# One rotation table, reordered first blocks, and turned scores from masked keys

## Chip, cores and metric

The kernel runs on the 8 NeuronCores of one Trainium2 chip, each core on 4 of the 32 sequences, with no exchange between cores. The time is the device time of the slowest core in microseconds; the shown time is a median of executions. Engines: TensorE (PE; weight loads are listed apart as PEld), VectorE (DVE), ScalarE (ACT), GpSimd (POOL), SyncE (SP). DMAs are issued from the queues of SP and ACT.

## The reference

Two layers on x of shape (32, 128, 128), each with cross attention to a context of the same shape and a feed-forward part:

```
x = x + xattn0(layernorm(x), ctx)          # 16 heads of 8, rotary positions, softmax(q k / sqrt(8)) v, Wo
x = x + moe(layernorm(x))                  # 8 experts, 128 -> 256 -> 128, top 2, relu
x = x + xattn1(layernorm(x), ctx)          # same shape, biases, keys limited to the 65 positions up to the query
x = x + bitlinear_ffn(layernorm(x))        # 128 -> 512 -> 128, ternary weights, 8-bit activations, gelu
```

All four parts are computed in full, in float32 except where values are exact in bfloat16.

## The kernel before

One core holds its 4 sequences in SBUF from start to end. A unit u is a layer and a sequence: u = 0..3 are layer 0, u = 4..7 layer 1. There are no loops at run time and no planner: each engine has one instruction stream, written out by hand as a list of calls (PE's begins at L940, ACT's at L1132, DVE's at L1442, POOL's at L583), and semaphores between them. PSUM's eight banks are given out by a fixed table (BANKS, L59), which every PE step consults for what it has to wait for (`held_before`).

**Input.** The inputs are gathered into packs, one DMA each (PACKS, L89). SP issues a, b, d, f, g, i and then the biases (`block.sync`, L419); ACT issues c, e, h, j (`second_queue`, L970). Pack a has sequence 0 and the identity, b the context, key weights and key rotation table of the first block, c the query weights, query rotation table, the head mask `hmask` and `pick`, d sequence and context 1, e sequences and contexts 2 and 3.

**Attention of one unit.** POOL and DVE normalise x; PE turns it (`turn_xn`), ACT copies it out. PE projects queries (`project_q`) and keys (`project_k`, for runs of sequences numbered j) twice, once with partner columns, and DVE multiplies by cosine and sine tables and adds (`rotate_q`, `rotated_q`, `rotate_k`, `rotated_k`). The query table carries the factor 8**-0.5. The 128 columns of Q or K are 16 heads of 8. A row group of 32 rows of the array holds 4 heads, so the heads of a group are told apart by a mask: K4[u] holds the keys four times, each with one head of four kept (`mask_keys` on POOL, `mask_keys_act` on ACT for units 0 and 1), and Q4 holds the queries likewise (`mask_queries` on POOL, L485, four buffers).

`scores(u)` (L721) has Q stationary and K4 moving, gives scores with queries on partitions, and DVE takes the maximum (`maxima`, L1235). `scores_turned(u)` computes them again with keys on partitions: for layer 1 first the window mask (L749), then K stationary and Q4 moving, 4 matmuls of 512 columns, one for each row group (L753), then the negated maxima by way of `pick` (L761, 16 small matmuls in bfloat16). ACT takes the exponential (`exps`, L1044) and PE multiplies by the values (`weighted`, L780).

**Order around the change.** PE begins with filler matmuls on a constant tile (`keep_warm`, L608, 28 of 512 columns in all), between which stand turn_xn(0), project_k(0), project_q(0), project_k(1), scores(0). POOL's list has mask_queries(0) to (7) between its other duties: `norm_eps` (L462) and `inverse_std` (L471), the gate of the experts (`gate_gap`, `gate_weights`, `gate_picks`), `with_bo`, and the rounding of the ternary weights (`ternary_round`, `ternary_low`, `ternary_high`, L539). Experts run between about 37 and 75 us (L869 first layer, L884 second).

Of the kernel before, what the change touches and what calls it, by code (L numbers as in the profile page):

```python
# [10 lines left out]
ALU = mybir.AluOpType  # L11
# [21 lines left out]
ROWS = 4  # L33
# [57 lines left out]
    "b": (("ctx0", S), ("wk0", 2 * D), ("ropek0", 2 * 128)),  # L91
    "c": (("wq0", 2 * D), ("ropeq0", 2 * 128), ("hmask", PER_ROW), ("pick", PER_ROW)),
# [6 lines left out]
    "j": (("wk1", 2 * D), ("wq1", 2 * D), ("wv1", D), ("rope1", 4 * 128), ("mask", ROWS * 2 * 64), ("bq", 2), ("bk", 2),  # L99
# [5 lines left out]
def build(nc, t, out):  # L105
    ctx = ExitStack()
    with ctx:
        def sb(name, shape, dt=F32):
            return ctx.enter_context(nc.sbuf_tensor(name, shape, dt))
# [13 lines left out]
        def split(name, n):  # L123
            return packed(name).rearrange("p (a d) -> p a d", a=n)
# [4 lines left out]
        rope_q = [split("ropeq0", 2), split("rope1", 4)[:, 0:2, :]]  # L129
        rope_k = [split("ropek0", 2), split("rope1", 4)[:, 2:4, :]]  # L130
# [47 lines left out]
        Q4 = [sb(f"Qmasked{i}", [128, PER_ROW, 128]) for i in range(4)]  # L178
# [90 lines left out]
        q4_ready = sem("q4_ready")  # L269
# [159 lines left out]

        @block.gpsimd  # L430
        def _(pool):
# [53 lines left out]
            def mask_queries(u):  # L485
                if unseen(pool, loaded["c"], 16):
                    pool.wait_ge(loaded["c"], 16)
                if unseen(pool, q_ready, u + 1):
                    pool.wait_ge(q_ready, u + 1)
                if unseen(pool, st_ps, PAIRS * (u - 3)):  # L490
                    pool.wait_ge(st_ps, PAIRS * (u - 3))
                pool.tensor_tensor(Q4[u % 4][:, :, :], Q[u][:, :].unsqueeze(1).broadcast_to([128, PER_ROW, 128]),  # L492
                                   hmask.unsqueeze(2).broadcast_to([128, PER_ROW, 128]), ALU.mult
                                   ).then_inc(q4_ready, 1)

            def rotate_k1(j):
                L, first, n = KEYS[j]
                if unseen(pool, k_biased, layer1_run(j) + 1):
                    pool.wait_ge(k_biased, layer1_run(j) + 1)
                pool.tensor_tensor(ktmp[j][:, :, :].rearrange("p a (b t) -> p a b t", b=n),  # L500
                                   kbias[j][:, :, :].rearrange("p a (b t) -> p a b t", b=n),
                                   rope_k[L].unsqueeze(2).broadcast_to([128, 2, n, 128]), ALU.mult
                                   ).then_inc(k_turning, 1)
# [81 lines left out]
            spread_pick(); mask_queries(0); mask_queries(1); mask_keys(2); norm_eps(0, 3); mask_keys(3)  # L585
            inverse_std(0, 3); rotate_k1(3); mask_queries(2); mask_queries(3); constants(5); norm_eps(1, 0)
# [12 lines left out]
        def _(pe):  # L599
# [340 lines left out]
            keep_warm(10, "xn", 0); turn_xn(0); keep_warm(8, "k", 0); project_k(0); project_q(0); keep_warm(6, "xn", 2); project_k(1)  # L940
            scores(0); keep_warm(3, "xn", 2); turn_xn(1); project_k(2); keep_warm(1, "xn", 2); turn_xn(2)
# [27 lines left out]
        def _(act):  # L969
            def second_queue():  # L970
                for p in "cehj":
                    act.dma_start(packs[p][:, :], t[f"pack_{p}"]).then_inc(loaded[p], 16)
# [159 lines left out]
            first_table(); second_queue(); xnT_out(0); mask_keys_act(0); xnT_out(1); mask_keys_act(1); xnT_out(2)  # L1132
# [22 lines left out]
        def _(dve):  # L1155
# [41 lines left out]
            def rotate_k(j):  # L1197
# [3 lines left out]
                if unseen(dve, loaded["bj"[L]], 16):  # L1201
                    dve.wait_ge(loaded["bj"[L]], 16)
                dve.tensor_tensor(ktmp[j][:, :, :].rearrange("p a (b t) -> p a b t", b=n),
                                  bank("k", j)[:, 0:2 * n * 128].rearrange("p (a b t) -> p a b t", a=2, b=n),
                                  rope_k[L].unsqueeze(2).broadcast_to([128, 2, n, 128]), ALU.mult
# [9 lines left out]
            def rotate_q(u):  # L1215
# [8 lines left out]
                dve.tensor_tensor(qtmp[u % 2][:, :, :], both, rope_q[L], ALU.mult).then_inc(q_turning, 1)  # L1224
# [218 lines left out]
            rotate_q(0); norm_stats(0, 1); rotated_q(0); norm_moments(0, 1); rotate_k(1); norm_stats(0, 2)  # L1443
            rotated_k(1); norm_stats(0, 3); norm_moments(0, 2); normalise(1); maxima(0, 0); normalise(2)
# [32 lines left out]
def constants():  # L1477
# [15 lines left out]
    for L, f in enumerate(freqs):  # L1493
# [5 lines left out]
        q_scale = np.float32(DH ** -0.5)  # L1499
        tables = np.stack([cc * q_scale, ss * q_scale, cc, ss], 0)  # L1500
# [3 lines left out]
    out["hmask"] = ((p[:, None] // DH) % PER_ROW == np.arange(PER_ROW)[None, :]).astype(np.float32)  # L1504
# [69 lines left out]
```

## Time and profile before

| | |
|---|---|
| median of 3 runs | 111.77 us (111.72 to 125.48) |
| profiled execution | 111.53 us |
| its span, slowest core | 109.3 us (cores 108.3 to 109.3) |
| busy: PE, PEld, DVE, ACT, POOL | 99.7, 69.7, 72.0, 59.8, 51.2 us |
| share of PE in the span | 91% |
| input moved | 5.30 MB read |

Busy time is that of an engine that has an instruction under way; it says nothing of whether something else waits for it. The chain of waits is followed back from the last instruction to whatever released each step. Idle time that is called "issue" has no releaser in the profile.

### The profile page before, as it was taken

Reading aid. Unit: us, or ns where it says so; the run is one execution under the profiler, and the core shown is the slowest. Engines: PE = TensorE matmul, PEld = TensorE weight load, DVE = VectorE, ACT = ScalarE, POOL = GpSimd, SP = SyncE. Lnnn points to the kernel's source line nnn. Section 1 sums busy time; section 2 is a strip of 40 time slices with the busy share of each in tenths; the row PEclk is TensorE's granted clock in tenths of the full one; section 3 lists DMA queues with packets and bytes.
Section 4 is the critical chain, followed back from the end, with each engine's and each line's share of the span. In section 5 each row is a group of like instructions: output and inputs, shape, how many; then the busy total and the mean of one; then the engine's idle time right before and its main releaser. Section 6 shows DMA issues by size and latency. Waiting matters only on the chain.

```text
span 109.3 us, 2921 instructions; the slowest of 8 cores (108.3 to 109.3 us)
## 1 busy us (share of the span) xinstructions
PE 99.7 (91%) x1104; PEld 69.7 (64%) x1104; DVE 72.0 (66%) x245; ACT 59.8 (55%) x149; POOL 51.2 (47%) x101
## 2 busy tenths in 40 slices
PE   6998995898999999999999999999889989799771
PEld 2264582474786889979999986595446537433440
DVE  5415999765962425529573868998975427999871
ACT  5004354465579483364466563281287388598970
POOL 8600768104704262968941448930999004362000
PEclk9999999999999999999999999999999999999997
DMA  3999999700000000000000000000000000000012
GB/s 59 196 248 315 297 325 301 191 19 6 0 0 0 6 3 3 0 6 0 0 0 0 0 6 0 0 3 6 0 0 6 0 6 0 0 3 0 0 30 72
DMA packets 2462, 5.75 MB, mean 53 GB/s; under 512 B 272, under 2 KB 1424, under 8 KB 2192
## 3 DMA queue, kind: packets, MB, share of 16 engines
q1 hardware_dynamic: 1872, 3.07, 9.9%
q10 hardware_dynamic: 576, 2.50, 8.1%
q8 instruction: 9, 0.15, 0.5%
q14 instruction: 5, 0.04, 0.1%
HBM read 5.30 MB, written 0.26 MB: 51 GB/s over the span
## 4 chain that ended last, share of the span: by engine, by line
PE 47%; DVE 15%; issue 9%; ACT 9%; POOL 8%; DMA 8%; SPq 1%; DVEq 0%; ACTq 0%; POOLq 0%
PE PS L869 12%; PE PS L884 11%; DMA pack_d<-in_pack_d 8%; DVE nmax L1235 6%; PE PS L721 4%; PE PS L780 4%; PE PS L753 3%; POOL Qmasked L492 3%; ACT hact L1113 2%; ACT P L1044 2%; PE PS L654 2%; POOL fw1q L539 1%; PE PS L855 1%; POOL fw2q L539 1%; DVE pack_e L1342 1%
## 5 line engine op out<-in xcount | busy, mean ns | idle before, releaser
L1235 DVE TENSOR_REDUCE nmax<-PS 128x8 f32<-128x1024 f32 x16 | 19.1, 1219 | 3.9 <-PE PS L721 3.8
L1085 ACT ACTIVATE hid<-PS,pack_f 128x128 f32<-128x128 f32 (+1 forms) x48 | 16.4, 401 | 8.7 <-PE PS L869 8.4
L1044 ACT ACTIVATE P<-PS 128x1024 f32<-128x1024 f32 x16 | 15.9, 1027 | 5.4 <-PE PS L761 5.4
L462 POOL TENSOR_SCALAR var_eps<-moments 128x1 f32<-128x1 f32 x16 | 3.6, 227 | 28.5 <-DVE moments L1175 28.4
L869 PE MATMUL PS<-xgT,pack_g 128*128 128x128 f32 (+1 forms) x96 | 16.7, 312 | 0.0
L884 PE MATMUL PS<-pack_h,hid 128*128 128x128 f32 x128 | 16.7, 276 | 0.0
L884 PEld LDWEIGHTS PS<-pack_h,hid 128*128 128x128 f32 x128 | 15.6, 192 | 0.2
L869 PEld LDWEIGHTS PS<-xgT,pack_g 128*128 128x128 f32 x96 | 13.8, 191 | 0.8
L721 PE MATMUL PS<-Kmasked,Q 32*128 32x512 f32 x64 | 9.1, 639 | 1.9 <-DVE nmax L1235 1.5
L608 PE MATMUL PS<-warm 128*128 128x512 bf16 x28 | 9.0, 469 | 1.0 <-POOL warm L435 1.0
L471 POOL TENSOR_TENSOR rstd<-var_eps,minus_half 128x1 f32<-128x1 f32 x16 | 9.0, 568 | 0.6
L753 PE MATMUL PS<-Qmasked,K 32*128 32x512 f32 x64 | 9.0, 632 | 0.1
L492 POOL TENSOR_TENSOR Qmasked<-Q,pack_c 128x512 f32<-128x512 f32 x8 | 8.2, 1040 | 1.0 <-DVE Q L1229 1.0
L780 PE MATMUL PS<-P,V 128*32 128x128 f32 x256 | 8.4, 276 | 0.0
L987 ACT COPY xnT<-PS 128x128 f32<-128x128 f32 x8 | 2.1, 261 | 9.3 <-PE PS L619 9.2
L780 PEld LDWEIGHTS PS<-P,V 128*32 128x32 f32 x256 | 6.4, 109 | 1.1 <-issue 0.3
L1342 DVE SCALAR_TENSOR_TENSOR pack_e<-PS,comb,pack_e 128x128 f32<-128x128 f32 x16 | 5.5, 346 | 2.1 <-PE PS L884 1.7
L608 PEld LDWEIGHTS PS<-warm 128*128 128x128 bf16 x28 | 3.0, 115 | 5.3 <-issue 3.0
L481 POOL TENSOR_TENSOR Kmasked<-K,pack_c 128x512 f32<-128x512 f32 x6 | 6.2, 1039 | 0.4 <-DVE K L1212 0.4
L500 POOL TENSOR_TENSOR ktmp<-kbias,pack_j 128x512 f32<-128x512 f32 x2 | 2.5, 1270 | 6.5 <-ACT kbias L1011 6.5
L1342 DVE SCALAR_TENSOR_TENSOR pack_a<-PS,comb,pack_a 128x128 f32<-128x128 f32 x8 | 2.7, 344 | 4.2 <-PE PS L884 4.0
L761 PEld LDWEIGHTS PS<-mT,pick 32*128 32x128 bf16 x128 | 2.8, 93 | 4.3 <-issue 4.3
(175 smaller groups left out, 192.3 us busy)
## 6 DMA issues: line engine op xcount, KB each, us to landing
pack_h<-in_pack_h ACTq DMA_DIRECT2D x1, 1024.0 KB, 12.0
pack_g<-in_pack_g SPq DMA_DIRECT2D x1, 1024.0 KB, 18.2
pack_j<-in_pack_j ACTq DMA_DIRECT2D x1, 834.5 KB, 18.1
pack_i<-in_pack_i SPq DMA_DIRECT2D x1, 512.0 KB, 18.4
pack_b<-in_pack_b SPq DMA_DIRECT2D x1, 320.0 KB, 6.0
pack_e<-in_pack_e ACTq DMA_DIRECT2D x1, 320.0 KB, 8.2
pack_c<-in_pack_c ACTq DMA_DIRECT2D x1, 260.0 KB, 4.9
fb<-in_fb SPq DMA_DIRECT2D x1, 256.0 KB, 16.7
```

The costliest lines, as they stand in the source:

```text
L471: pool.tensor_tensor(rstd[:, ln, s:s + 1], var_eps[:, ln, s:s + 1], minus_half[:, :], ALU.pow).then_inc(rstd_ready[ln], 1)
L492: pool.tensor_tensor(Q4[u % 4][:, :, :], Q[u][:, :].unsqueeze(1).broadcast_to([128, PER_ROW, 128]), hmask.unsqueeze(2).broadcast_to([128, ...
L608: pe.matmul(bank(*use)[:, 0:512], warm[:, :], warm[:, :].unsqueeze(1).broadcast_to([128, 4, 128]), start=True, stop=True)
L721: mm = pe.matmul(into[r], Q[u][row_group(r), :], K4[u][row_group(r), :, :], start=(L == 0), stop=True, skip_group_check=True)
L753: pe.matmul(into[r], K[L][row_group(r), s, :], Q4[u % 4][row_group(r), :, :], start=(L == 0), stop=False, skip_group_check=True)
L780: mm = pe.matmul(bank("o", u)[32 * i:32 * i + 32, 128 * p:128 * p + 128], V[L][:, s, first:first + 32], P[u % 4][:, h, :], start=(a == 0), ...
L869: mm = pe.matmul(bank("hid", g, e)[:, c * n * 128:(c + 1) * n * 128], w1[:, e, c * 128:(c + 1) * 128], xgT[g][:, :, :], start=True, stop=T ...
L884: mm = pe.matmul(bank("y", g, e)[:, b * 128:(b + 1) * 128], hid[expert(g, e) % HID_BUFFERS][:, c, b, :], w2[:, e, c, :], start=(c == 0), s ...
L1044: act.activation(P[u % 4][:, 8 * p:8 * p + 8, :], bank("turned", u, p).rearrange("p (h q) -> p h q", h=8), ACT.Exp).then_inc(exp_ready, 1)
L1085: act.activation(hid[expert(g, e) % HID_BUFFERS][:, c, 0:n, :], bank("hid", g, e)[:, c * n * 128:(c + 1) * n * 128].rearrange("p (b q) -> ...
L1235: dve.tensor_reduce(nmax[:, u, 8 * p:8 * p + 8], bank("max", u, p).rearrange("p (h k) -> p h k", h=8), AX.X, ALU.max, negate=True).then_in ...
L1342: dve.scalar_tensor_tensor(x, bank("y", g, e)[:, b * 128:(b + 1) * 128], comb[:, first + b, e:e + 1], x, ALU.mult, ALU.add).then_inc(m_y_a ...
```

## The change

Both layers now have one rotation table for queries and keys (cosine and sine, without the factor); the factor 8**-0.5 moves into `hmask`, so K4 carries it. `scores_turned` uses K4 as the stationary operand (one head of four at a time, 16 matmuls of 128 columns) and the plain Q as the moving one; Q4 and mask_queries are gone. Packs: the query weights get a pack of their own (q), c holds the table, the mask and `pick`, b loses its table, j is 256 words shorter. SP issues a, c, d, f, g, i; ACT issues b, q, e, j, h. PE's, DVE's and POOL's lists are reordered at the start, and POOL's between units 4 and 7.

```diff
-    "b": (("ctx0", S), ("wk0", 2 * D), ("ropek0", 2 * 128)),
-    "c": (("wq0", 2 * D), ("ropeq0", 2 * 128), ("hmask", PER_ROW), ("pick", PER_ROW)),
+    "b": (("ctx0", S), ("wk0", 2 * D)),
+    "c": (("rope0", 2 * 128), ("hmask", PER_ROW), ("pick", PER_ROW)),
+    "q": (("wq0", 2 * D),),
...
-            for p in "abdfgi":
+            for p in "acdfgi":
...
-            spread_pick(); mask_queries(0); mask_queries(1); mask_keys(2); norm_eps(0, 3); mask_keys(3)
-            inverse_std(0, 3); rotate_k1(3); mask_queries(2); mask_queries(3); constants(5); norm_eps(1, 0)
+            spread_pick(); mask_keys(2); norm_eps(0, 3); mask_keys(3)
+            inverse_std(0, 3); rotate_k1(3); constants(5); norm_eps(1, 0)
...
-            gate_gap(2); rotated_k1(4); gate_weights(2); gate_picks(2); norm_eps(2, 2); with_bo(0); with_bo(1)
-            mask_keys(6); mask_queries(4); with_bo(2); inverse_std(2, 2); ternary_low(1); norm_eps(2, 3)
-            inverse_std(2, 3); mask_keys(7); mask_queries(5); mask_queries(6); ternary_high(0); ternary_high(1)
-            mask_queries(7); with_bo(3); norm_eps(3, 0); biased(0); inverse_std(3, 0); norm_eps(3, 1); biased(1)
+            rotated_k1(4); mask_keys(6); mask_keys(7); gate_gap(2); gate_weights(2); gate_picks(2); ternary_low(1)
+            norm_eps(2, 2); inverse_std(2, 2); with_bo(0); with_bo(1); ternary_high(0); with_bo(2)
+            ternary_high(1); norm_eps(2, 3); inverse_std(2, 3)
+            with_bo(3); norm_eps(3, 0); biased(0); inverse_std(3, 0); norm_eps(3, 1); biased(1)
...
-                for r in range(ROWS):
-                    pe.matmul(into[r], K[L][row_group(r), s, :], Q4[u % 4][row_group(r), :, :], start=(L == 0),
-                              stop=False, skip_group_check=True)
+                for j in range(PER_ROW):
+                    for r in range(ROWS):
+                        pe.matmul(into[r][:, j * 128:(j + 1) * 128], K4[u][row_group(r), j, :], Q[u][row_group(r), :],
+                                  start=(L == 0 and j == 0), stop=False, skip_group_check=True)
...
-            keep_warm(10, "xn", 0); turn_xn(0); keep_warm(8, "k", 0); project_k(0); project_q(0); keep_warm(6, "xn", 2); project_k(1)
-            scores(0); keep_warm(3, "xn", 2); turn_xn(1); project_k(2); keep_warm(1, "xn", 2); turn_xn(2)
+            keep_warm(6, "xn", 0); project_k(0); keep_warm(3, "xn", 0); turn_xn(0); keep_warm(2, "q", 0); project_q(0)
+            keep_warm(2, "xn", 2); project_k(1); keep_warm(2, "xn", 2); scores(0); keep_warm(3, "xn", 2); turn_xn(1); project_k(2); keep_warm(1, "xn", 2); turn_xn(2)
...
-            first_table(); second_queue(); xnT_out(0); mask_keys_act(0); xnT_out(1); mask_keys_act(1); xnT_out(2)
+            first_table(); second_queue("bqejh"); xnT_out(0); mask_keys_act(0); xnT_out(1); mask_keys_act(1); xnT_out(2)
...
-            rotate_q(0); norm_stats(0, 1); rotated_q(0); norm_moments(0, 1); rotate_k(1); norm_stats(0, 2)
-            rotated_k(1); norm_stats(0, 3); norm_moments(0, 2); normalise(1); maxima(0, 0); normalise(2)
+            rotate_q(0); norm_stats(0, 1); rotated_q(0); norm_moments(0, 1); rotate_k(1); rotated_k(1)
+            normalise(1); norm_stats(0, 2); norm_moments(0, 2); maxima(0, 0); norm_stats(0, 3); normalise(2)
```

## Rows read from the trace of the kernel before

**Rows 1.** The page: chain's shares by engine; costliest groups (busy, mean ns, idle before).

```profile
PE 47%; DVE 15%; issue 9%; ACT 9%; POOL 8%; DMA 8%; SPq 1%; DVEq 0%; ACTq 0%; POOLq 0%
...
L753 PE MATMUL PS<-Qmasked,K 32*128 32x512 f32 x64 | 9.0, 632 | 0.1
L492 POOL TENSOR_TENSOR Qmasked<-Q,pack_c 128x512 f32<-128x512 f32 x8 | 8.2, 1040 | 1.0 <-DVE Q L1229 1.0
```

**Rows 2.** The chain in order of time, core 6 (start us, us, what).

```profile
1.16 0.43 SPq L420
...
1.64 8.40 DMA pack_d<-in_pack_d
...
10.08 0.72 PE PS L654 x4
...
13.55 1.13 DVE nmax L1235
...
19.40 1.14 PE PS L721 x8
...
20.82 1.01 PE PS L780 x32
...
49.21 3.57 PE PS L884 x32
...
80.36 1.51 POOL fw1q L539
...
84.75 6.89 issue
```

**Rows 3.** Timeline of core 2 (start us, us, engine, line, operation).

```profile
0.98 3.70 PE L608 MATMUL PS<-warm 128*128 128x512 bf16 x10 [0.98 <-POOL warm L435]
...
18.40 1.14 PE L721 MATMUL PS<-Kmasked,Q 32*128 32x512 f32 x8 [1.46 <-DVE nmax L1235]
```

**Rows 4.** Spans of the cores.

```profile
core 2: 108.3 us, clock 1.000
```

**Rows 5.** DMA issues of core 6 (KB, us from issue to landing).

```profile
pack_b<-in_pack_b SPq DMA_DIRECT2D x1, 320.0 KB, 6.0
pack_e<-in_pack_e ACTq DMA_DIRECT2D x1, 320.0 KB, 8.2
pack_c<-in_pack_c ACTq DMA_DIRECT2D x1, 260.0 KB, 4.9
...
pack_a<-in_pack_a SPq DMA_DIRECT2D x1, 128.0 KB, 2.6
```

**Rows 6.** Timeline of core 6, first 12 us.

```profile
0.98 4.43 PE L608 MATMUL PS<-warm 128*128 128x512 bf16 x10 [0.98 <-POOL warm L435]
...
5.54 1.89 PE L608 MATMUL PS<-warm 128*128 128x512 bf16 x8
...
10.72 1.14 PE L721 MATMUL PS<-Kmasked,Q 32*128 32x512 f32 x8
...
11.03 0.56 POOL L471 TENSOR_TENSOR rstd<-var_eps,minus_half 128x1 f32<-128x1 f32 x1
```

**Rows 7.** Timeline of PE on core 6, turned scores of unit 6.

```profile
85.67 1.14 PE L753 MATMUL PS<-Qmasked,K 32*128 32x512 f32 x8
86.64 0.40 PE L761 MATMUL PS<-mT,pick 32*128 32x128 bf16 x16
```

**Rows 8.** Groups of weight loads by form, core 6.

```profile
L753 PEld LDWEIGHTS PS<-Qmasked,K 32*128 32x128 f32 x64 | 2.7, 183 | 2.0 <-issue 1.8
```

**Rows 9.** Timeline of POOL and VectorE, core 6, 57 to 78 us.

```profile
57.37 0.35 DVE L1180 TENSOR_SCALAR xn<-pack_a,moments,rstd 128x128 f32<-128x128 f32 x1
...
61.03 0.19 POOL L546 TENSOR_TENSOR gap<-top 128x1 f32<-128x1 f32 x1 [3.18 <-DVE top L1301]
...
76.39 0.23 POOL L462 TENSOR_SCALAR var_eps<-moments 128x1 f32<-128x1 f32 x1 [4.50 <-DVE moments L1175]
...
77.69 0.67 DVE L1180 TENSOR_SCALAR xn<-pack_e,moments,rstd 128x128 f32<-128x128 f32 x1
```

More of the change, by code:

```diff
@@ L98 @@
     "i": (("fw1", F), ("fw2", FC * D)),
-    "j": (("wk1", 2 * D), ("wq1", 2 * D), ("wv1", D), ("rope1", 4 * 128), ("mask", ROWS * 2 * 64), ("bq", 2), ("bk", 2),
+    "j": (("wk1", 2 * D), ("wq1", 2 * D), ("wv1", D), ("rope1", 2 * 128), ("mask", ROWS * 2 * 64), ("bq", 2), ("bk", 2),
           ("bv", 1)),
@@ L128, in build @@
         wq, wk, wv = [split("wq0", 2), split("wq1", 2)], [split("wk0", 2), split("wk1", 2)], [packed("wv0"), packed("wv1")]
[L129 to L130 removed]
+        rope = [split("rope0", 2), split("rope1", 2)]
         ident, iota, hmask, picksmall, wg = (packed(name) for name in ("ident", "iota", "hmask", "pick", "wg"))
@@ L177, in build @@
         Q = [sb(f"Q{u}", [128, 128]) for u in range(UNITS)]
-        Q4 = [sb(f"Qmasked{i}", [128, PER_ROW, 128]) for i in range(4)]
         V = [sb(f"V{L}", [128, B, VALUES]) for L in range(2)]
@@ L483, in mask_keys @@
                                    ).then_inc(k4_ready, 1)
[L485 to L494, printed above, removed]
             def rotate_k1(j):
@@ L501, in rotate_k1 @@
                                    kbias[j][:, :, :].rearrange("p a (b t) -> p a b t", b=n),
-                                   rope_k[L].unsqueeze(2).broadcast_to([128, 2, n, 128]), ALU.mult
+                                   rope[L].unsqueeze(2).broadcast_to([128, 2, n, 128]), ALU.mult
                                    ).then_inc(k_turning, 1)
@@ L660, in project_q @@
                 if u == 0:
-                    if unseen(pe, loaded["c"], 16):
-                        pe.wait_ge(loaded["c"], 16)
+                    if unseen(pe, loaded["q"], 16):
+                        pe.wait_ge(loaded["q"], 16)
                 if L == 1:
@@ L969, in _, with second_queue @@
         def _(act):
-            def second_queue():
-                for p in "cehj":
+            def second_queue(those):
+                for p in those:
                     act.dma_start(packs[p][:, :], t[f"pack_{p}"]).then_inc(loaded[p], 16)
@@ L1200, in rotate_k @@
                     dve.wait_ge(k_ps, j + 1)
-                if unseen(dve, loaded["bj"[L]], 16):
-                    dve.wait_ge(loaded["bj"[L]], 16)
+                if unseen(dve, loaded["cj"[L]], 16):
+                    dve.wait_ge(loaded["cj"[L]], 16)
                 dve.tensor_tensor(ktmp[j][:, :, :].rearrange("p a (b t) -> p a b t", b=n),
                                   bank("k", j)[:, 0:2 * n * 128].rearrange("p (a b t) -> p a b t", a=2, b=n),
-                                  rope_k[L].unsqueeze(2).broadcast_to([128, 2, n, 128]), ALU.mult
+                                  rope[L].unsqueeze(2).broadcast_to([128, 2, n, 128]), ALU.mult
                                   ).then_inc(k_turning, 1)
@@ L1223, in rotate_q @@
                 both = qbias[u % 2][:, :, :] if L else bank("q", u)[:, 0:256].rearrange("p (a t) -> p a t", a=2)
-                dve.tensor_tensor(qtmp[u % 2][:, :, :], both, rope_q[L], ALU.mult).then_inc(q_turning, 1)
+                dve.tensor_tensor(qtmp[u % 2][:, :, :], both, rope[L], ALU.mult).then_inc(q_turning, 1)
             def rotated_q(u):
@@ L1498, in constants @@
         cc, ss = c[:, pair].T, (s[:, pair] * np.where(second, 1.0, -1.0)).T
-        q_scale = np.float32(DH ** -0.5)
-        tables = np.stack([cc * q_scale, ss * q_scale, cc, ss], 0)
+        tables = np.stack([cc, ss], 0)
         rope.append(np.tile(tables, (1, H, 1)).transpose(1, 0, 2))
@@ L1503, in constants @@
     p = np.arange(128)
-    out["hmask"] = ((p[:, None] // DH) % PER_ROW == np.arange(PER_ROW)[None, :]).astype(np.float32)
+    out["hmask"] = ((p[:, None] // DH) % PER_ROW == np.arange(PER_ROW)[None, :]).astype(np.float32) * np.float32(DH ** -0.5)
     row = (p % 32)[:, None]
@@ L1545 @@
         "fw2": [a["L1_ffn_W2"].T.reshape(FC, 128, D).transpose(1, 0, 2)],
-        "ropeq0": [consts["rope"][:, 0, 0:2]], "ropek0": [consts["rope"][:, 0, 2:4]], "rope1": [consts["rope"][:, 1]],
+        "rope0": [consts["rope"][:, 0]], "rope1": [consts["rope"][:, 1]],
         **{name: [consts[name]] for name in ("ident", "identb", "mask", "hmask", "pick", "iota")},
```

3 lines of the change are left out of this document (removed).

## The prediction, made before the change was timed

> **What bounds the kernel now.** The profiled execution took 111.53 us: 109.3 us of span on the slowest core (core 6) and 2.2 us around it; the median shown, 111.77, is 0.24 higher. TensorE is busy 91% of the span, but that counts filler, so the chain of waits comes first: PE's own work is 47% of it, VectorE's 15%, input transfers 8% [rows 1]. Put in order of time the chain starts with the landing of pack_d (1.64 to 10.04), takes project_k(1), stays in VectorE's queue until scores(2) at 19.40, and is almost wholly PE's from there to the second layer's attention [rows 2]. So there are four stretches: loads to 10 us, VectorE to 19.4, PE to about 76, a mixed tail.
>
> How much does an earlier start give back? The cores themselves are the test. Core 2 starts scores(2) at 18.40, core 6 at 19.40; the spans are 108.3 and 109.3 [rows 2 to 4]. A difference of 1.0 us at the third score block is still 1.0 at the end: behind that block the program moves rigidly, and what is gained before 19.4 us arrives whole.
>
> **Part 1, the packs.** SP's queue carried a, b, d (128, 320, 160 KB: d ended 608 KB), ACT's carried c, e, h [rows 5]. Now SP carries a, c, d. Pack c shrinks from 260 to 132 KB (264 words by 128 partitions), so d ends 420 KB. ACT carries b (192 KB), q (128), e (320), then j before h. When does d land? Nearest row from below: old b ended 448 KB of the same queue at 1.16 + 6.0 = 7.2 us [rows 2, 5]. From above: d's 8.4 us scaled by all bytes of a to e, 1060 KB for 1188, is 7.5, so 9.1. I take the middle, 8.1: the two queues slow each other, and old d, 160 KB behind b, needed 2.9 us more. Likewise b lands at about 4.8 (1.1 + 3.7, between a's 2.6 for 128 KB and c's 4.9 for 260 KB); c between 4.8 and 6.0; q, with 320 KB of its queue, between 6.0 and 6.9; e, which ended 580 KB at 9.7, ends 640 KB: 8.6 to 10.2 [rows 5]. h comes later, but its first reader is the experts' second layer, far behind the stretch of [rows 2] that is at issue: nothing.
>
> **Part 2, the early blocks.** PE's order becomes 6 fillers, project_k(0), 3, turn_xn(0), 2, project_q(0), 2, project_k(1), 2, scores(0). Ten fillers take 4.43 us at first, eight take 1.89 later: 0.43 and 0.24 each [rows 6]. With b at 4.8: keys 5.25, fillers 5.9, turn and ScalarE's copy until 6.55, q lands at 6.8, queries 7.25, fillers 7.7, then a wait for d at 8.1. So d still ends the wait, by 0.4 us.
> From d (call it D) VectorE's queue goes: norm_stats(0,1), Q(0), moments; project_k's 0.72 [rows 2] brings rotate_k(1) to D+0.8, rotated at D+1.4. normalise(1) needs POOL's rstd, which ended at 11.03 + 0.56, 1.6 behind d [rows 6]: D+1.65 to 1.9. Then norm_stats(0,2), which needs e, at 10.0: covered while e lands by then. maxima(0,0) runs from D+2.3, norm_stats(0,3), normalise(2) and maxima(0,1) end it at D+5.05. Before, that maximum ended at 13.55 + 1.13 = 14.68 = D+4.64 [rows 2]. So the order alone costs 0.4 us (the chain through keys and rstd has nothing beside it any more) and the earlier D pays 1.94. Behind it VectorE's queue to scores(2) is unchanged, 4.7 us. PE keeps ahead: scores(0) at D+1.0, turn_xn(1) D+2.8, project_k(2) until D+3.8, turn_xn(2) and project_q(1) until D+4.8, for rotate_q(1) at D+5.05. Gain: 14.68 - (8.1 + 5.05) = **1.5 us**; with D = 7.2 it is 2.4, with D = 9.1 it is 0.5.
>
> **Part 3, turned scores.** Of each block 4 matmuls with 512 moving columns go (8 records) and 16 with 128 columns come (32 records), masked keys stationary. Columns are equal, weight loads fourfold. The block takes 0.97 us now, from its first record to the first pick matmul (85.67 to 86.64) [rows 7]. The new form is eight rounds of four records side by side. A float32 record of 128 columns takes 0.11 us in a row of them (L884, 3.57 for 32); L780's 32 records, four to a round, took 1.01 in all [rows 2]. I take 8 by 0.11 and 0.1 for the first load, 0.99 to 1.0: +0.03 a block, **+0.24** for eight, all on PE's path. Bounds: -0.1 a block (first load hidden), and rival C above.
> The loads of four row groups run side by side: 64 of 183 ns each are busy for only 2.7 us in all [rows 8]. The Trainium skill (TensorE: Matmul & The Clock Gate, The mechanism) has a load overlap matmuls in flight only where the row group differs, and here every round comes back to the same four. By that rule the sum would be some 7 us longer. L780, whose rounds also come back to the same columns of the array, shows no such price.
>
> **Part 4, POOL.** Eight mask_queries of 1.04 us go. PE's turned scores had been idle for 0.1 us in all ahead of 64 records [rows 1], so none of these was waited for. The chain names them in the tail only on the way into 6.89 us of issue at 84.75, where POOL had nothing due [rows 2]: worth nothing. Rotated K(4), mask_keys(6) and (7) move ahead of gate_gap(2), by 0.73 + 2.08 us and gaps; POOL had idled 3.18 there [rows 9]: free, with 0.2 us to spare. Two ternary_high (1.51 [rows 2] and about the same) move ahead of norm_eps(2,3) while one mask_queries leaves: 2.0 us more, in 4.50 of idleness [rows 9]: hidden; without that cover all of it would delay turn_xn(7). A secondary gain is left. VectorE's normalise(7) took 0.67 with a mask on POOL beside it, the same form 0.35 at 57.37 [rows 9]. turn_xn(7), exps(4,0) and scores_turned(5) queue behind it, and rotate_q(7) has another mask beside it. Between 0 and 0.4; I take **-0.15**, as PE's turn_max(5) stands ahead of turn_xn(7).
> The scale in the mask instead of the table: same instructions and shapes, nothing.
>
> **Sum.** 111.53 - 1.5 + 0.24 - 0.15 = 110.1 us.
>
> **Rivals.**
> (A) The clock rises late. Now PE has no hole before 5.4 us. Core 6's ten fillers of 512 columns take 0.44 each, which is 1.2 GHz; core 2's take 3.70 together, so its clock rose on the way; the next eight take 0.24, near 2.4 GHz [rows 3, 6]. After the change six fillers end at 3.5 and PE idles until 4.8. If the rise is put off, the path runs at half rate: keys 5.7, fillers 7.0, turn and copy 7.75, fillers 8.05, queries 8.9, fillers 9.8, keys of block 1 10.7, fillers, scores(0) at 11.5 instead of 10.72 [rows 6]; with its own slower records the maximum is 0.9 later: 112.4, slower than before. A rise at t gives back half of 11.5 - t: until 6.7 the forecast holds, from 9.7 on the change loses. For it: one late core of eight decides the time. Against: VectorE held PE back for over 1 us before scores(2) at 19.40 and its records are not longer than later ones. Chance 0.2.
> (B) d comes as early as old b did, D = 7.2, and e by 9.1: 109.2 us. For it: h's packets no longer run beside d. Against: PE's path above has only 0.4 us of room. Chance of under 109.5: 0.2.
> (C) Loads do not overlap matmuls of their own row group. A round is 0.21, eight are 1.7, 0.85 more a block: 111.53 - 1.65 + 6.8 = 116.7. Chance 0.03.
> (D) The change does not make the start earlier, because d or e comes late (e at 11.5, 640 KB at the old rate of 580, and more): about 111.4. Chance 0.12. The forecast, 109.5 to 110.8, has 0.45.
>
> **Numbers.** What a measurement of this kernel can tell from no change is about 2%, 2.2 us: faster is under 109.5, slower over 114.0. Faster takes (B), 0.2; slower (C) and mishaps, 0.05; the rest 0.75. The range goes from (B)'s 109.1 to 112.0, which takes in (D) and most of (A); above it is left about 0.1, below it as much.
>
> **What would show it.** Right: pack_d landing at 7.2 to 9.1; scores(0) near 9.1 and scores(2) near 17.9 on the slowest core; the turned block 0.99 long; VectorE's xn near 76 us in 0.35. (A): the fillers behind project_k(0) at 0.43 each on that core. (C): turned blocks of 1.7. (D): VectorE waiting for pack_e ahead of norm_stats(0,2). The forecast is wrong at its root if the shift at scores(2) is not the shift of the span.

## The result and the profile after

The changed kernel takes **113.77 us** (median of 4 runs, 113.65 to 114.26) where the kernel before took 111.75 beside it: the ratio is 1.018, with a 95% interval of 1.014 to 1.022. That is slower by 1.8%, where 110.1 was forecast with a range of 109.1 to 112.0. Some executions of these kernels are in a slower state, with a lower clock on the cores of one die (the 125.48 us of the kernel before was one), and all ratios leave them out. The profiled execution took 113.65 us; its spans and mean clocks:

```profile
core 0: 108.1 us, clock 0.993
...
core 5: 110.2 us, clock 1.000
core 6: 109.8 us, clock 0.995
core 7: 111.5 us, clock 0.977
```

Before, the spans were 108.3 to 109.3. Core 0 now stands at the forecast's place, core 6 is 0.5 over the slowest core of before, and core 7, which decides the time, another 1.7 over that and with the lowest clock. Two different things hold them back. From the page (core 7), the granted clock in 40 slices of 2.8 us, the chain by engine, and two groups (busy, mean ns, idle before):

```profile
PEclk9999999985999999999999999999999999999996
...
PE 51%; DVE 20%; issue 17%; DMA 4%; ACT 3%; POOL 3%; DVEq 0%; ACTq 0%; POOLq 0%
...
L739 PE MATMUL PS<-Q,Kmasked 32*128 32x128 f32 x256 | 9.3, 281 | 0.1
...
L658 PE MATMUL PS<-xnT,pack_q 128*128 128x128 f32 x16 | 3.3, 324 | 2.5 <-issue 2.5
```

The share of "issue" in the chain rose from 9% [rows 1] to 17%, the clock dips in slices 9 and 10, and the projection of queries (now L658) has 2.5 us of idleness ahead of it that nothing released. The timeline of TensorE on core 7 shows the place (start us, us, line, [idle before]):

```profile
17.96 1.14 PE L708 MATMUL PS<-Kmasked,Q 32*128 32x512 f32 x8 [1.42 <-DVE nmax L1221]
...
21.82 0.38 PE L658 MATMUL PS<-xnT,pack_q 128*128 128x128 f32 x1
24.71 1.01 PE L658 MATMUL PS<-xnT,pack_q 128*128 128x128 f32 x3 [2.51 <-issue]
...
27.22 0.63 PE L641 MATMUL PS<-pack_d,pack_j 128*128 128x128 f32 x2
27.79 1.14 PE L708 MATMUL PS<-Kmasked,Q 32*128 32x512 f32 x8
```

Scores(2) starts at 17.96, 1.4 us earlier than on the slowest core before [rows 2]. Then project_q(3) stops after the first of its four matmuls (a stretch like this, in which TensorE idles and the profile shows nothing that released it, is called a hole from here on), with the same operands in place for the other three, and goes on 2.5 us later. Nor is that all: the key projections behind it take 0.63 us for two matmuls, where core 0 has 0.39. Cores 1, 3 and 5 stop at the same matmul for 0.87, 0.87 and 1.42 us; cores 0, 2, 4 and 6 do not stop. Windows of core 7 (from:to, length, then busy time and count by engine):

```profile
core 7: us, PE busy (x) PEld busy (x) DVE busy (x) ACT busy (x) POOL busy (x), PEclk, DMA share, GB/s
0.00:22.20 22.20, 18.16 (x214) 11.18 (x214) 15.97 (x36) 8.43 (x21) 8.83 (x26) 1.00 0.78 226
...
24.40:27.80 3.40, 3.08 (x16) 2.86 (x16) 1.70 (x6) 0.00 (x0) 0.00 (x0) 0.50 0.03 7
```

Behind the hole the granted clock is 0.50 for 3.4 us (1.2 GHz). The hole and the clock together bring core 7 from scores(2) + 89.9 (19.40 to 109.3 before [rows 2]; here that would be 107.9) to 111.5. Of the 3.6 us, 2.5 are the hole, and the rest goes to the slow matmuls.

What is the hole? The first of those stretches has a number to keep in mind: up to the hole TensorE has run 214 matmuls and 214 weight loads, 214 pairs. The DMA queues of core 7 between 22 and 23 us (packets, MB, share):

```profile
q1 hardware_dynamic: 100, 0.05, 24.3%
q8 instruction: 1, 0.02, 6.1%
```

One packet of instructions, 16 KB, goes at about 22.4 us. The input on q1 ends in the same microsecond, and between 23 and 24 us no queue moves anything. TensorE resumes 2.3 us after that packet starts (22.45 to 24.71). On core 0 the packet goes between 19 and 20 us and there is no hole. In the kernel before, core 7's packet also goes between 22 and 23, and TensorE doesn't notice (windows again):

```profile
core 7: us, PE busy (x) PEld busy (x) DVE busy (x) ACT busy (x) POOL busy (x), PEclk, DMA share, GB/s
0.00:22.20 22.20, 19.58 (x158) 11.19 (x162) 15.24 (x35) 8.13 (x20) 10.88 (x28) 1.00 0.85 235
...
0.00:27.00 27.00, 23.91 (x214) 14.06 (x218) 18.06 (x43) 10.80 (x24) 12.17 (x30) 1.00 0.73 198
```

It had run 158 matmuls by then and reached its 214th only at 27 us. So this is the theory for core 7: **TensorE runs out of instructions**, because the change lets it reach the 215th pair about 5 us earlier, and the block that has it comes behind the input. That this queue is TensorE's is inferred, from the 2.3 us between its packet and TensorE's return. (The expectations below speak of record 441 for the same place: they count about a dozen semaphore instructions with the 428 of the 214 pairs.)

The other delay is on core 6. TensorE's timeline there:

```profile
0.98 2.74 PE L595 MATMUL PS<-warm 128*128 128x512 bf16 x6 [0.98 <-POOL warm L433]
5.24 1.22 PE L641 MATMUL PS<-pack_b 128*128 128x128 f32 x4 [1.52 <-DMA pack_b<-in_pack_b]
6.25 1.49 PE L595 MATMUL PS<-warm 128*128 128x512 bf16 x3
...
10.95 1.14 PE L708 MATMUL PS<-Kmasked,Q 32*128 32x512 f32 x8
...
19.81 1.14 PE L708 MATMUL PS<-Kmasked,Q 32*128 32x512 f32 x8 [1.42 <-DVE nmax L1221]
```

Six fillers, a hole of 1.5 us until pack_b lands, and then fillers of 0.43 each: 1.2 GHz, as rival (A) had it. (This is read from the durations; the granted clock is printed as 1.00 there, as its record on this core begins at 9.6 us.) Scores(0) starts at 10.95, where core 6 had 10.72 before [rows 6]. Cores 1, 2, 3 and 5 look alike (scores(0) at 10.2 to 10.7); cores 0, 4 and 7 got the full clock in time and start scores(0) at 9.1 to 9.4. The length of the hole does not sort them: core 0 had one of 1.67 us and core 7 one of 1.50, and both ran project_k(0) at the full clock right behind it (0.71 us, where core 6 took 1.22). Scores(2) on core 6 is at 19.81 and its span 109.8: again 90.0 between them.

Pack_d (7.1 us) and pack_q (5.9) landed sooner than the forecast had them (8.1 and 6.8), pack_b later (5.2 for 4.8) (core 7, KB, us from issue to landing):

```profile
pack_b<-in_pack_b ACTq DMA_DIRECT2D x1, 192.0 KB, 4.1
pack_d<-in_pack_d SPq DMA_DIRECT2D x1, 160.0 KB, 5.4
...
pack_q<-in_pack_q ACTq DMA_DIRECT2D x1, 128.0 KB, 4.3
```

And the turned block is no longer than it was (timeline of core 0):

```profile
20.67 1.17 PE L739 MATMUL PS<-Q,Kmasked 32*128 32x128 f32 x32
21.64 0.43 PE L747 MATMUL PS<-mT,pick 32*128 32x128 bf16 x16
```

From its first record to the first pick matmul it takes 0.97, as before [rows 7].

### The profile page after: what moved, and what is told of

It reads as the page before. It is cut to its first block, busy times and chain, and to the rows that moved or that the text cites. A ratio compares the mean times of both kernels' runs of the same rounds, so it can differ in the third digit from the quotient of the medians.

```text
span 111.5 us, 3272 instructions; the slowest of 8 cores (108.1 to 111.5 us)
## 1 busy us (share of the span) xinstructions
PE 98.9 (89%) x1287; PEld 74.5 (67%) x1287; DVE 70.8 (63%) x245; ACT 59.9 (54%) x149; POOL 43.0 (39%) x93
## 4 chain that ended last, share of the span: by engine, by line
PE 51%; DVE 20%; issue 17%; DMA 4%; ACT 3%; POOL 3%; DVEq 0%; ACTq 0%; POOLq 0%
PE PS L855 12%; PE PS L870 11%; DVE nmax L1221 6%; PE PS L708 4%; DMA pack_b<-in_pack_b 4%; PE PS L766 4%; PE PS L641 3%; PE PS L739 3%; PE PS L658 3%; DVE absmax L1407 2%; POOL rstd L469 2%; DVE stats L1156 1%; PE PS L841 1%; DVE pack_e L1328 1%; ACT hact L1099 1%
## 5 line engine op out<-in xcount | busy, mean ns | idle before, releaser
L855 PE MATMUL PS<-xgT,pack_g 128*128 128x128 f32 (+1 forms) x96 | 16.7, 312 | 0.0
L870 PE MATMUL PS<-pack_h,hid 128*128 128x128 f32 x128 | 16.7, 276 | 0.0
L739 PE MATMUL PS<-Q,Kmasked 32*128 32x128 f32 x256 | 9.3, 281 | 0.1
L739 PEld LDWEIGHTS PS<-Q,Kmasked 32*128 32x128 f32 x256 | 8.0, 186 | 2.0 <-issue 1.3
L595 PE MATMUL PS<-warm 128*128 128x512 bf16 x19 | 6.5, 459 | 1.0 <-POOL warm L433 1.0
L487 POOL TENSOR_TENSOR ktmp<-kbias,pack_j 128x512 f32<-128x512 f32 x2 | 2.6, 1277 | 10.7 <-ACT kbias L997 10.7
L658 PE MATMUL PS<-xnT,pack_q 128*128 128x128 f32 x16 | 3.3, 324 | 2.5 <-issue 2.5
L1210 DVE TENSOR_TENSOR qtmp<-PS,pack_c 128x256 f32<-128x256 f32 x4 | 1.7, 417 | 5.2 <-PE PS L658 5.2
## 6 DMA issues: line engine op xcount, KB each, us to landing
pack_g<-in_pack_g SPq DMA_DIRECT2D x1, 1024.0 KB, 12.9
pack_h<-in_pack_h ACTq DMA_DIRECT2D x1, 1024.0 KB, 16.6
pack_i<-in_pack_i SPq DMA_DIRECT2D x1, 512.0 KB, 16.7
fb<-in_fb SPq DMA_DIRECT2D x1, 256.0 KB, 17.9
```

Of the source, the lines that this page charges most:

```text
L595: pe.matmul(bank(*use)[:, 0:512], warm[:, :], warm[:, :].unsqueeze(1).broadcast_to([128, 4, 128]), start=True, stop=True)
L739: pe.matmul(into[r][:, j * 128:(j + 1) * 128], K4[u][row_group(r), j, :], Q[u][row_group(r), :], start=(L == 0 and j == 0), stop=False, sk ...
L855: mm = pe.matmul(bank("hid", g, e)[:, c * n * 128:(c + 1) * n * 128], w1[:, e, c * 128:(c + 1) * 128], xgT[g][:, :, :], start=True, stop=T ...
L870: mm = pe.matmul(bank("y", g, e)[:, b * 128:(b + 1) * 128], hid[expert(g, e) % HID_BUFFERS][:, c, b, :], w2[:, e, c, :], start=(c == 0), s ...
```

## The experiments

Three theories: (I) TensorE's instructions come late, behind the input; (II) the clock rises late because of the hole behind six fillers; (III) the new turned form is dearer in itself. Runs 1 to 4 were made on one chip, on which the kernel before took 112.53 us, 5 to 12 on others, where it took 111.7 to 111.8. A ratio is always against the kernel before on the same chip.

### 1. The turned form alone

```diff
  (kernel before, mask_queries gone)
-   pe.matmul(into[r], K[L][row_group(r), s, :], Q4[u % 4][row_group(r), :, :], ...)
+   for j in range(PER_ROW): pe.matmul(into[r][:, j*128:(j+1)*128], K4[u][row_group(r), j, :], Q[u][row_group(r), :], ...)
```

> The kernel before with one part of the change: masked keys stationary in the turned scores, no masked queries; packs, tables and the order of the early blocks as before. Theory I (PE runs out of instructions): the 96 records more of units 0 and 1 bring project_q(3) near the point where PE needs its next 16 KB of instructions, at about 23.2 us instead of 27, while that transfer starts only as the input ends (22 to 23.5) and is usable some 2.3 us behind its start; so PE stands 1 to 3 us idle near 23 us on most cores and the time is 113 to 115.5. Theory II (only the filler hole at the start costs, by the clock): no hole at 23 us, scores(0) at 10.7 as before, 111.5 to 112.0. Theory III (weight loads of the same row group do not overlap): the turned block takes 1.7 instead of 0.97 us and the time is about 117.

Measured: 114.89 us, ratio 1.024 (1.017 to 1.031). With the packs and the first steps of before there is a hole of over 1 us on five cores (and of 0.26 on core 3), but in another step: inside the pick matmuls of unit 1. Core 7, timeline, and then the windows up to the hole:

```profile
24.96 0.29 PE L747 MATMUL PS<-mT,pick 32*128 32x128 bf16 x8 [2.20 <-issue]
```

```profile
0.00:22.70 22.70, 19.24 (x214) 12.02 (x214) 15.74 (x36) 8.13 (x20) 8.84 (x26) 1.00 0.87 233
```

Another function and other operands, but again 214 and 214. The place fits to the single matmul: this kernel has 28 fillers where the changed one has 19, and it stops nine matmuls earlier in the list, eight of the pick and one of project_q(3). That is what (I) needs; (II) and (III) know of no count. Turned blocks take no 1.7 us: (III) falls as the forecast's rival C.

### 2. More instructions early on

```diff
-            ... keep_warm(6, "xn", 2); project_k(1)
+            ... keep_warm_small(48, "xn", 2); project_k(1)      # 32 columns each
```

> The kernel before with six fillers of 512 columns (1.3 us) replaced by 48 of 32 columns (about 1.2 us) ahead of project_k(1): 84 instructions more, the same filler time, nothing of the change. Theory I: the instruction count alone brings the wait, PE idle for 1 to 3 us near 23 us, 113 to 115.5. Theories II and III: 111.5 to 112.2, as the work is the same.

Measured: 112.53 us, ratio 0.998 (0.996 to 1.001), no hole anywhere. A miss for theory (I) in its plain form, in which more instructions ahead of 22 us make the hole. The instruction packet now went at 15.4 to 17.4 us; on core 7 it is in the window from 15 to 18 us:

```profile
q8 instruction: 1, 0.02, 1.9%
```

With the count reached earlier, the block seems to be asked for earlier too. So what matters is the time that TensorE takes from the point at which a block is asked for to the point at which it is needed. No such packet of any run started before 103 pairs. From the 110th to the 214th pair the kernel before takes 7.9 us, the changed one 5.7, run 1 5.7 to 5.9 and this run 8.4 to 8.6. One thing stays open: here the packet started 0.9 to 2.8 us behind the 110th pair although input was under way until 21.7 us and later, so input in flight does not hold it for as long in every case.

### 3. The change with the old turned form

```diff
  (changed kernel, mask_queries put back)
-   for j in range(PER_ROW): ... K4[u] stationary, Q[u] moving
+   K[L] stationary, Q4[u % 4] moving, 4 matmuls of 512 columns
```

> The changed kernel with the old turned scores (masked queries moving, eight mask_queries on POOL back). Theory I: no PE hole near 22 us, the core that was at 111.5 falls to 108 or 109, and what is left is the late clock: slowest core about 109.8, time 111.8 to 112.4. Theory II: time as the changed kernel, 113.6. My forecast's Part 3 (+0.24 for the new form) would make it only 0.2 faster than the changed kernel.

Measured: 113.24 us, ratio 1.006 (1.002 to 1.010). No hole near 22 us (6.8 us between the 110th and the 214th pair); what is left is (II): on cores 1, 2, 3, 4 and 7 the clock rises at 8.6 to 10.0 us and scores(0) starts as late as 11.2.

### 4. The last large input later

```diff
-            first_table(); second_queue("bqejh"); ...
+            first_table(); second_queue("bqej"); ...   exps(0, 0); exps(0, 1); second_queue("h"); ...
```

> The changed kernel with pack_h (1 MB) issued by ScalarE behind exps(0,1), near 19 us, instead of at the start. Theory I: the input queues run empty at about 17 us, the instruction transfer is through by 19 or 20 and no PE hole is left near 22: 111.8 to 112.4, bounded by the late clock. If the request for instructions is made only when PE gets to a certain place (not queued behind input), the hole stays: 113.6.

Measured: 112.61 us, ratio 1.000 (0.997 to 1.002), so 1.8% better than the change as it stands. Pack_h is issued at about 16.6 us. The packets go at 16.7 to 21.9 us; five cores have no hole, core 5 one of 0.19, cores 2 and 1 have 0.87 and 2.18 (core 1, timeline and windows):

```profile
23.65 0.60 PE L658 MATMUL PS<-xnT,pack_q 128*128 128x128 f32 x3 [2.18 <-issue]
...
26.31 1.72 PE L708 MATMUL PS<-Kmasked,Q 32*128 32x512 f32 x8
```

```profile
0.00:21.40 21.40, 18.13 (x214) 11.19 (x214) 16.11 (x36) 8.37 (x21) 8.84 (x26) 1.00 0.69 196
```

Moving one DMA that TensorE doesn't need before 37 us changes TensorE's holes: it is the input that the instructions queue behind. This run is also 0.6% under run 3, which has six fillers and no hole; why, no run tells.

### 5. More instructions between request and need

```diff
-            project_q(1); project_v(0); project_q(2); turn_max(0); scores(1); scores_turned(0); scores(2)
+            ... scores(1); scores_turned(0); keep_warm_small(48, "max", 2, 0); scores(2)
```

> The kernel before with 48 matmuls of 32 columns (96 records, nothing of the change) put where PE idles anyway, between scores_turned(0) and scores(2), 18.1 to 19.3 us. Refined theory I, after t2: the transfer of PE's next 16 KB of instructions starts no earlier than PE's record 240 or so, stands behind input until 19 to 23 us, is usable 2.3 us later and is needed at record 441; so what counts is how long PE takes from record 240 to 441 (7.7 us before, 5.6 after the change), not the count alone. Here that stretch gets 96 records more at no time: PE idle 1 to 3 us near 23 to 24 us on cores whose transfer starts behind 21 us, time 114 or more on a chip where before is 112.5. If the count does not matter: as before, within 0.5%.

Measured: 115.10 and 115.45 us, beside 111.72 for the kernel before, so about 3.2% more; for an interval that is too few. The same 48 small matmuls as in run 2, on the kernel before as there, but in the idle time ahead of scores(2). Core 4, timeline, and then the windows up to the hole:

```profile
25.56 0.29 PE L768 MATMUL PS<-mT,pick 32*128 32x128 bf16 x8 [2.08 <-issue]
```

```profile
0.00:23.30 23.30, 21.69 (x214) 12.48 (x214) 15.69 (x36) 8.13 (x20) 10.90 (x28) 1.00 0.85 227
```

Core 3 has a hole of 1.68 and core 5 one of 0.29; the other five have none. Between 110 and 214 pairs there are 4.8 us in this kernel. Run 2 without and this run with the hole, from the same instructions at two places, is what the refined theory says and the plain count doesn't.

### 6. Ten fillers first

```diff
-            keep_warm(6, "xn", 0); project_k(0); ...
+            keep_warm(10, "xn", 0); project_k(0); ...
```

> The changed kernel with 10 fillers instead of 6 ahead of project_k(0), so that PE has no hole while pack_b is on its way. Clock theory: the clock rises by 3.8 to 6.5 us on all cores, scores(0) comes at 8.5 to 9.5 us instead of up to 11.0; but PE then meets the missing instructions earlier (21.5 to 22 us against a transfer that starts as late as 22.4), more cores show the hole of 2 us and more and a fallen clock behind it, so the time stays at 113 to 114. Rival: the filler hole was all that mattered: 110.5.

Measured: 114.58 us, ratio 1.023 (1.018 to 1.028). All cores start scores(0) by 9.9 us: (II) is cured. But with it more cores reach the 215th pair early, and five have a hole of over 1 us; the worst in the timeline of core 4:

```profile
25.14 0.23 PE L747 MATMUL PS<-mT,pick 32*128 32x128 bf16 x3 [3.36 <-issue]
```

The four added fillers moved the break by four matmuls, from the second of project_q(3) to the last three of the pick ahead of it. The late clock had partly hidden the hole, and the cure of the clock alone made the kernel no faster. On core 7 there is a hole of 2.54 us, and behind it the clock stays up, other than in the changed kernel (timeline and window):

```profile
24.60 0.23 PE L747 MATMUL PS<-mT,pick 32*128 32x128 bf16 x3 [2.54 <-issue]
...
24.60:28.00 3.40, 2.93 (x25) 2.07 (x25) 1.61 (x6) 2.67 (x4) 0.39 (x1) 1.00 0.02 7
```

### 7. Both: the old turned form and ten fillers

The edits of 3 and 6 together (7.5 us between 110 and 214 pairs).

> The changed kernel with the old turned scores and 10 fillers: both causes taken away. My forecast's Parts 1 and 2 then show unmixed: scores(0) at 8.5 to 9.5, no hole at 22 us, 1.5 us less than before (ratio 0.985 to 0.99). If the new order of the early blocks is itself at fault, no less than before.

Measured: **110.82 us**, ratio 0.9915 (0.9888 to 0.9942), no hole. 3 and 7 differ by four fillers, 6 and 7 by the turned form: -1.4% (by the ratios, as the two ran on different chips) and -3.1%. No third cause is needed beside these two. Of the 1.5 us forecast for the start some 0.9 have arrived. Timeline of core 6, the slowest (span 108.6):

```profile
7.89 0.71 PE L671 MATMUL PS<-xnT,pack_q 128*128 128x128 f32 x4 [0.46 <-DMA pack_q<-in_pack_q]
...
9.84 1.14 PE L721 MATMUL PS<-Kmasked,Q 32*128 32x512 f32 x8
...
18.74 1.14 PE L721 MATMUL PS<-Kmasked,Q 32*128 32x512 f32 x8 [1.45 <-DVE nmax L1235]
...
77.04 0.68 DVE L1180 TENSOR_SCALAR xn<-pack_e,moments,rstd 128x128 f32<-128x128 f32 x1
```

### 8. Ten fillers, new form throughout, the last input at 24 us

```diff
-            bias_k(3); oT_out(1); mT_out(2); ...
+            bias_k(3); second_queue("h"); oT_out(1); mT_out(2); ...      # and ten fillers first
```

> The changed kernel with 10 fillers and pack_h issued by ScalarE behind bias_k(3), near 25 us: the new turned form stays. Input then ends near 17 to 18 us, so the instruction transfer starts by 18 to 19 and is usable by 21: hole gone or under 0.5 us, ratio to before 0.985 to 0.99. If instructions are late for another reason than the queued input, the hole stays and the time is 113.

Measured: 111.62 us, ratio 0.997 (0.994 to 0.9995), 2.6% under run 6. The new form stays; only the bytes in the way are moved, and the holes are gone on seven cores. Core 0 has one of 0.89 us at the same count (214 and 214 by 21.1 us) and, a block later, another of 0.61; there the packet goes at 29.0 us, as pack_h itself ends, and TensorE resumes at 31.3, again 2.3 us behind its start. Core 0 is the slowest of the profiled execution.

### 9. The new form for the late units only

```diff
+                if L == 0:      # units 0 to 3: old form, mask_queries
+                    ...
+                else:           # units 4 to 7: new form, no mask_queries
```

> The changed kernel with ten fillers first, the old turned scores (masked queries, 8 records) for units 0 to 3 and the new ones (32 records) for units 4 to 7, whose records come after 75 us, when no input is on its way. Theory (instruction transfer late behind input): the 441st record of TensorE stays where it was with the old form throughout, so no hole near 22 us on any core, and slowest core and ratio as in the run with the old form throughout (110.8 us, 0.99) less what VectorE's normalise(7) wins without a mask on POOL beside it: 110.6 to 110.8, ratio 0.988 to 0.992. Rival (the new form itself costs, by its loads or its 24 more records a block, about 0.2 us in each): four blocks give +0.8, 111.6. A plain price for more records anywhere would show here as well.

Measured: 110.58 us, ratio 0.9889 (0.9863 to 0.9916). 96 more matmuls and as many weight loads behind 75 us cost nothing that is seen. The median is 0.24 under run 7's, within the uncertainty of both. Normalise(7) is what Part 4 said (timeline of VectorE, core 3; 0.68 in run 7, [rows 9] before):

```profile
77.10 0.34 DVE L1186 TENSOR_SCALAR xn<-pack_e,moments,rstd 128x128 f32<-128x128 f32 x1
```

### 10 and 11. The query weights earlier

```diff
-            for p in "acdfgi":          second_queue("bqejh")
+            for p in "aqcdfgi":         second_queue("bejh")
```

> The changed kernel with ten fillers first and the old turned scores (110.8 us), and with pack_q issued by SP right behind pack_a instead of by ACT behind pack_b. Theory (with both other causes gone the start waits for pack_q: on the slowest core it landed at 7.85 us, and project_q(0) began at 7.89; from there Q, scores(0) at 9.84 and the first maximum at 11.21 follow): q lands by 5 us, project_q(0) starts behind turn_xn(0) at about 7.1 to 7.3, and scores(0) moves to about 9.1 on the slowest core, if pack_d, now behind 128 KB more of its queue, lands by 8.3: 110.2 us, ratio 0.986. Rival (pack_d is what ends the wait): d lands at 8.3 to 9.0 and the ratio is 0.99 to 1.0.

> The two before together: pack_q by SP behind pack_a, ten fillers first, new turned scores for units 4 to 7 alone. Theory: the gains add, 110.0 us, ratio 0.984 to 0.988; no hole near 22 us. Rival (pack_d decides): as the run without the earlier pack_q, 110.6 to 110.8 or worse.

Measured: 117.80 us, ratio 1.055 (1.052 to 1.058), and 118.23 with the edit of 9 as well, 1.056 (1.051 to 1.061). A clear miss in size: the rival was right that pack_d decides, but it comes not at 8.3 to 9.0. Core 0, DMA issues, and timeline:

```profile
pack_j<-in_pack_j ACTq DMA_DIRECT2D x1, 706.5 KB, 9.1
...
pack_d<-in_pack_d SPq DMA_DIRECT2D x1, 160.0 KB, 10.8
```

```profile
12.94 1.22 PE L654 MATMUL PS<-pack_d,pack_b 128*128 128x128 f32 x4 [4.56 <-DMA pack_d<-in_pack_d]
...
14.95 2.09 PE L721 MATMUL PS<-Kmasked,Q 32*128 32x512 f32 x8
...
25.70 0.71 PE L721 MATMUL PS<-Kmasked,Q 32*128 32x512 f32 x4 [1.45 <-DVE nmax L1235]
```

128 KB ahead of d on one queue put it off by 5 us, while 706 KB of the other queue (needed later) overtook it. Behind the wait the clock fell once more (scores(0) takes 2.09 instead of 1.14). The span of this core is 115.6: scores(2) + 89.9, as in run 7 (18.74 and 108.6).

The two runs also show how long the instruction packet takes with no input ahead of it. Here TensorE reaches its 110th pair at 23.4 to 26.3 us, behind the input, and the packet starts at most 1.5 us later; in the changed kernel it starts 2.7 to 6.3 us later. On core 0 of run 10, the count at 26.2 us (107 matmuls) and the one packet between 27.0 and 27.5 us:

```profile
0.00:26.20 26.20, 19.19 (x107) 10.63 (x111) 13.68 (x33) 7.42 (x17) 10.88 (x28) 0.87 0.64 192
...
q8 instruction: 1, 0.02, 12.0%
```

### 12. Fewer fillers between the first steps

Against run 9:

```diff
-            keep_warm(10, ..); project_k(0); keep_warm(3, ..); turn_xn(0); keep_warm(2, ..); project_q(0); keep_warm(2, ..); project_k(1); keep_warm(2, ..); scores(0)
+            keep_warm(10, ..); project_k(0); keep_warm(1, ..); turn_xn(0); keep_warm(1, ..); project_q(0); keep_warm(1, ..); project_k(1); keep_warm(1, ..); scores(0)
```

> The kernel with ten fillers first and the new turned scores for units 4 to 7 alone (110.58 us, ratio 0.989), with one filler instead of three, two, two and two between project_k(0), turn_xn(0), project_q(0), project_k(1) and scores(0): five fillers of 0.22 us less. Theory (of the 1.5 us that the forecast gave the early start only 0.9 arrive because TensorE's own list, and no longer pack_d, sets scores(0): turned rows at 6.4 us behind fillers, keys of block 1 at 8.3 although pack_d is there at 7.4): scores(0) moves forward by up to 0.7 us on cores where pack_q is there by 6.5, and by 0.1 to 0.3 where it lands at 7.3; the slowest core gains 0.2 to 0.5: 110.1 to 110.4 us, ratio 0.984 to 0.987. Rival 1 (pack_q or pack_d ends the wait in every case): no change, 0.989. Rival 2 (with fewer fillers TensorE idles and its clock rises or stays later): clock below full ahead of scores(0) on some core and a ratio of 1.0 or more.

Measured: **110.29 us**, ratio 0.986 (0.983 to 0.988), the fastest of all, 1.4% under the kernel before and 3.1% under the changed one. Timeline of TensorE on the slowest core, core 2:

```profile
7.55 0.68 PE L671 MATMUL PS<-xnT,pack_q 128*128 128x128 f32 x4 [0.23 <-ACT xnT L993]
...
9.14 1.14 PE L721 MATMUL PS<-Kmasked,Q 32*128 32x512 f32 x8
...
12.70 0.33 PE L619 MATMUL PS<-pack_a,xn 128*128 128x128 f32 x1 [0.45 <-DVE xn L1186]
...
18.48 1.14 PE L721 MATMUL PS<-Kmasked,Q 32*128 32x512 f32 x8 [1.46 <-DVE nmax L1241]
```

TensorE had been waiting for its own fillers, not for pack_d. Scores(0) came forward by about 0.7 (9.84 on the slowest core in run 7), scores(2) by 0.3: behind scores(0) VectorE's list sets the pace.

## Why the prediction was wrong

**What bounds the kernel.** Right as far as it went: from scores(2) to the end of the span it is 89.8 to 90.3 us on every core without a hole, in the result and in runs 5 to 12, whether scores(2) starts at 18.48 or at 25.70. (On the chip of runs 1 to 4 it is up to 91.4 us, on cores with a lower granted clock, 0.97 on core 2 of run 3.) But "the program moves rigidly" was read from cores that differ by 1 us at most. It is rigid only while every resource behind it is in time. At 5.7 us instead of 7.9 between the 110th and the 214th pair, TensorE's instructions no longer were. The closing sentence, that the forecast is wrong at its root if the shift at scores(2) is not that of the span, is what happened on core 7: -1.4 at scores(2), +2.2 at the end.

**The missing step.** The count of what a step issues was made for columns and weight loads ("columns are equal, weight loads fourfold", +0.03 a block) and not for the delivery of the instructions themselves. In Part 3 eight blocks gained 24 matmuls and as many loads each; the block itself took 0.97 as predicted, even 0.02 less. The first two blocks' 96 instructions more are what brings the 215th pair from 27 to 22 us together with the earlier start. Row by row: 214 pairs at the hole in six kernels, in project_q and in the pick matmuls (runs 1, 4, 5, 6, 8 and the changed kernel), a packet on the instruction queue 2.2 to 2.5 us before TensorE resumes (3.1 on core 5 of run 4, where the packet itself took 1.6 instead of 0.9 to 1.1), holes that go when TensorE gets there later (3, 7) or the input gets out of the way (8 and 4, on seven and on five cores). The Trainium skill (Runtime: NRT & Kernel Launch, Instruction fetch mechanics) says that an engine's instructions are refilled in blocks of 16 KiB, 256 instructions each, by a DMA queue of the sequencer's own while it executes the current block, and calls the cost of a boundary "mostly hidden". The trace agrees on the size (one packet of 16 KB) and on a queue apart from the input's; hidden it is in the kernel before, and here it is not, 2.51 us on core 7. That the packet waits for the input is what runs 4 and 8 show, and runs 10 and 11, where it has none ahead of it. What starts the request, and where the packet waits, no run told apart.

**Rival (A), the late clock, was not 0.2.** It happened on five cores of eight, and with eight cores the slowest counts. Its sign was seen as written (fillers of 0.43 behind project_k(0)), its size somewhat too pessimistic: 10.95 for scores(0) instead of 11.5, span 109.8. By that core it would give 109.8 + 2.1 = 111.9 us, within the range. But run 3, which has this delay and no hole, took 1.006 times the kernel before, which is 112.4 us here: it may have been enough by itself to leave the range. Runs 3 and 7 set its price at 1.4%. What decides whether a core is late behind the same hole is not shown. The argument against it, that a hole of 1 us before scores(2) left the clock up, was about a clock that had risen already; it said nothing of one that had not. The row that bore on it stood ahead of the prediction: even with ten fillers in a row, core 6 had still run at 1.2 GHz at 5.4 us [rows 6].

**Part 1.** The middle was too late and the lower bound did not hold either: pack_d landed at 6.6 to 8.3 us on the eight cores, ahead of 7.2 on five of them (7.1 on core 7; D = 7.2 was rival (B)), pack_b at 5.2 instead of 4.8 on core 7. Rival (B)'s condition was met, without its time: PE's path had no room to use it. The term's method, bytes ahead on the queue, was tested by run 10 and fell: by it 548 KB instead of 420 would give 7.0 x 548 / 420 = 9.1 us, and it was 12.9.

**Part 2.** Scores(0) near 9.1 and scores(2) near 17.9 came out within 0.3 us on the three cores with the full clock (9.06 and 17.96 on core 7, 9.41 and 18.10 on core 4), and not on the slowest core, for which they were said. With both causes away the slowest core still has scores(2) at 18.74, and 0.9 us of the 1.5 arrive. The step that was mis-sized is "a wait for d at 8.1 ends it by 0.4 us": in run 7 pack_q at 7.85 and the fillers ended it, and run 12 got 0.3 us of it back against run 9 by taking fillers out.

**Part 3** in duration right, (C) refuted. The sum of (C) had a slip: 1.7 us for 0.97 is 0.73 more a block and 5.8 for eight, not 0.85 and 6.8; nothing else hangs on it. **Part 4** right in direction: normalise(7) 0.34 without a mask beside it, 0.68 with; the gain of -0.15 is compatible with run 9's -0.24, but neither is told apart from nothing. **(D)**, e late: didn't occur (pack_e landed at 8.9 us on core 7).

## What to carry to other kernels

Before an engine is given more and smaller instructions in a stretch where input is still streaming, count them: look at the DMA table's instruction queue, note when its packets go and which instruction was reached then, and see how much time the engine has from there to the next block. The sign is a hole called "issue" in the middle of one step, at the same instruction count in different kernels. When a kernel's early part is made faster, test the clock on each core, not on one: with eight cores a delay that hits any of them is the result. And two causes can hide each other, so take them away together before calling either of them harmless.

## What was not expected of the hardware

- From the start of a 16 KB packet of instructions until TensorE went on it took 2.2 to 2.5 us (22.45 to 24.71 on core 7). While inputs of 5 MB were under way the packet started 2.7 to 6.3 us behind the 110th pair in the changed kernel, and with no input ahead at most 1.5 us behind it (runs 10 and 11).
- A hole of 2.51 us in TensorE's work was followed by 3.4 us at half the clock (core 7 of the changed kernel; so were those of 2.18 us in run 4, 2.08 in run 5 and 3.36 in run 6). Holes of 2.54 us on cores 3 and 7 of run 6 and of 2.20 on core 7 of run 1 were not: the length of the hole alone does not decide it.
- The landing time of a pack isn't a function of the bytes ahead of it on its own queue: 128 KB more moved pack_d from 8.0 us (core 6 of run 7) to 12.9 (core 0 of run 10), while the other queue's 706 KB came through by 11.1.
- Weight loads that return to the same four row groups every round cost nothing seen: 32 records of 128 columns took 0.97 us, as did 8 of 512.
